# Decay differences by head on VectorE, magnitudes dropped on ScalarE, and the engines' work in a new order

### Which function is being tuned?

```python
h = x * rsqrt(mean(x * x) + EPS) * norm_w
proj = h @ in_proj_w.T                    # gate 8192, hBC 8192 + 2048, dt 128
hBC = silu(causal_conv(hBC, conv_w, conv_b))      # 4 taps
dt = softplus(dt + dt_bias)
A_cs = cumsum(-exp(A_log) * dt)           # by head, within a chunk
L[i, j] = exp(A_cs[i] - A_cs[j])          # for j <= i, else 0
Y_diag = ((C @ B.T) * L) @ (hid * dt)     # by head
y = Y_diag + Y_off + Dp * hid
yg = y * silu(gate)
y = yg * rsqrt(mean(yg * yg by group) + EPS) * gnorm_w
x1 = layernorm(x + x + y @ out_proj_w.T)
A_eff = sum_n lora_gate[n] * lora_A[n];  B_eff = sum_n lora_gate[n] * lora_B[n]
out = layernorm(x1 + x1 @ kernel + bias + x1 @ A_eff.T @ B_eff.T + shared pair)
```

### What does the change do?

VectorE now makes all decay differences, one head at a time: a subtraction of a per-partition value and a minimum with zero in one instruction of 128x128, 8 for each half of a group. The entries above the diagonal, which the minimum turns to zero before the exponential, are masked by the product that follows. ScalarE's magnitudes and GpSimd's differences are gone, and ScalarE's exponential waits for VectorE directly. The order of the work changes with it. At the start, the gate weights of tiles 4 to 7 are loaded earlier, the four gate tiles are computed before the turning of the decays, and the projection of tile 5 comes after the first two turned tiles. The first LoRA factor is summed by TensorE over four gated selectors (4 matmuls in place of 1) and no longer multiplied and added on GpSimd. Some splits of output weights come a tile earlier. At the end, the column sums of the last matrix are put in two parts, the second behind the last output projection.

```diff
@@ -324,13 +325,16 @@
             load_gate(3)
             load_tile(5)
             load_tile(6)
+            load_gate(4)
+            load_gate(5)
+            load_tile(7)
             sp.dma_start(la, lora_a).then_inc(s_la, 16)
-            load_tile(7)
+            load_gate(6)
+            load_gate(7)
+            load_tile(8)
             sp.dma_start(lb, lora_b).then_inc(s_lb, 16)
             sp.dma_start(ra[RANK:2 * RANK, :], lora_as).then_inc(s_lsh, 16)
             sp.dma_start(rb[RANK:2 * RANK, :], lora_bs).then_inc(s_lsh, 16)
-            for k in range(CT // 2, CT - 1):
-                load_gate(k)
             sp.wait_ge(s_cs, NC)
             sp.dma_start(cs_scr, pcs[:, OWN:]).then_inc(s_scr, 16)
             sp.wait_ge(s_ecs, 1)
@@ -341,14 +345,14 @@
             for g in range(NG):
                 for t in range(NT):
                     n = g * NT + t
-                    if 2 < n < NTILES + CT // 2 - 5:
+                    if 3 < n < NTILES + CT // 2 - 5:
                         load_tile(n + 5)
                     if n == 3:
                         sp.wait_ge(s_scr2, 16)
                         load_growth(0)
-                    if n == 4:
+                    if n == 6:
                         sp.dma_start(weff[:, :, :], ffn_w).then_inc(s_kern, 16)
-                    if t > 1 and n > 4:
+                    if t > 1 and n > 5:
                         load_gate(g * CT + t - 2 + GATE_LEAD)
                     if t == (6 if g == 0 else 3) and g < LAST:
                         load_decay(g + 1, 0)
...
+                ins = nc.tensor.matmul(bank[2][:, :], onesm[:, :], weff[:, k, :],
+                                       start=(k == 0), stop=(k == KD - 1))
+                if k == KD - 1:
+                    ins.then_inc(s_col, 1)
 
             def lora_factor(i):
                 pe.wait_ge(s_sel, 1)
-                pe.wait_ge(s_ladd, 2 * (i + 1))
-                need(pe, s_abc, i)
-                nc.tensor.matmul(bank[7][:, :], lsel, (la, lb)[i][:, 0, :], start=True, stop=True
-                                 ).then_inc(s_ab, 1)
+
+                if i == 0:
+                    pe.wait_ge(s_la, 16)
+                    for k in range(KD):
+                        ins = nc.tensor.matmul(bank[7][:, :], lsel[:, k, :], la[:, k, :],
+                                               start=(k == 0), stop=(k == KD - 1))
+                else:
+                    pe.wait_ge(s_ladd, 2)
+                    pe.wait_ge(s_abc, 1)
+                    ins = nc.tensor.matmul(bank[7][:, :], lone, lb[:, 0, :], start=True, stop=True)
+                ins.then_inc(s_ab, 1)
 
             def lora_product(k):
                 if k == 0:
@@ -574,13 +586,14 @@
             cross(0)
             project(3)
             project(4)
-            project(5)
+            for k in range(CT // 2, CT):
+                gate_tile(k)
+            lora_factor(0)
             turn_decays()
             turn_inputs()
             turn_hidden(0)
-            gate_tile(4)
             turn_hidden(1)
-            gate_tile(5)
+            project(5)
 
             for g in range(NG):
                 for t in range(6 if g == 0 else 0, NT):
@@ -597,13 +610,11 @@
                         form_own(2 * g)
                     if t > 1 and g > 0:
                         gate_tile(g * CT + t - 2)
-                    if n in (6, 7):
-                        gate_tile(n)
                     if n in (9, 10, 11, 12):
                         lora_product(n - 9)
                     project(n)
-                    if n in (6, 7):
-                        lora_factor(n - 6)
+                    if n == 8:
+                        lora_factor(1)
                     if g > 0 and t in (3, 5, 7):
                         project_out((g - 1) * NPAIR + (t - 3) // 2)
                     if g > 1 and t == 1:
@@ -622,13 +633,15 @@
             form_own(2 * LAST + 1, CT // 2 - 1, CT // 2)
             pe.wait_ge(sgd, 2 * NG)
             sum_squares(LAST - 1, gbank[:, 0:1]).then_inc(nrm, 1)
-            sum_columns()
             project_out(LAST * NPAIR + 1)
+            sum_columns(0)
+            sum_columns(1)
             project_out(LAST * NPAIR + 2)
-            project_out(LAST * NPAIR + 3, (0,))
             pe.wait_ge(nev, LAST)
             sum_last(gbank[:, 0:1])
-            project_out(LAST * NPAIR + 3, (1,))
+            project_out(LAST * NPAIR + 3)
+            sum_columns(2)
+            sum_columns(3)
 
             pe.wait_ge(accs, NG)
             for k in range(KD):
@@ -695,17 +708,9 @@
                 need(act, p4, a - 1)
                 nc.scalar.activation(sg[:, half(a)], gbank[:, :], ACT.Silu).then_inc(sgd, 1)
 
-            def magnitude(g, h):
-
-                if g == 0:
-                    act.wait_ge(dm0, h + 1)
-                else:
-                    act.wait_ge(dm, (g - 1) * 4 + 2 * (h + 1))
-                nc.scalar.activation(heads(g, h), heads(g, h), ACT.Abs).then_inc(dab, 1)
-
             def decay(g, h):
-                act.wait_ge(dab, 2 * g + h + 1)
-                nc.scalar.activation(heads(g, h), heads(g, h), ACT.Exp, scale=-1.0).then_inc(dex, 1)
+                act.wait_ge(dm, 2 * g + h + 1)
+                nc.scalar.activation(heads(g, h), heads(g, h), ACT.Exp).then_inc(dex, 1)
 
             def squares(a):
                 act.wait_ge(p4, a + 1)
@@ -769,7 +774,10 @@
                                      bias=tails[:, c:c + 1]).then_inc(s_dec, 1)
 
             conv_silu(3)
+            gate_silu(1)
             split_tile(7)
+            act.wait_ge(s_ab, 1)
+            nc.scalar.copy(ra[0:RANK, :], bank[7][0:RANK, :]).then_inc(s_abc, 1)
             conv_silu(4)
             conv_last(5)
 
@@ -787,48 +795,40 @@
                     conv_silu(n - 1)
                     if t == 3:
                         take_cross(g)
-                    if n in (7, 8):
-                        act.wait_ge(s_ab, n - 6)
-                        nc.scalar.copy((ra, rb)[n - 7][0:RANK, :], bank[7][0:RANK, :]).then_inc(s_abc, 1)
-                    if n == 6:
-                        magnitude(0, 0)
-                        magnitude(0, 1)
-                        decay(0, 0)
-                        decay(0, 1)
+                    if n == 9:
+                        act.wait_ge(s_ab, 2)
+                        nc.scalar.copy(rb[0:RANK, :], bank[7][0:RANK, :]).then_inc(s_abc, 1)
                     if t == 7 and 0 < g < LAST:
-                        magnitude(g + 1, 0)
-                    if t == 8 and 0 < g < LAST:
-                        magnitude(g + 1, 1)
                         decay(g + 1, 0)
                         decay(g + 1, 1)
-                    if n == NT:
-                        magnitude(1, 0)
                     if n == NT + 1:
-                        magnitude(1, 1)
                         decay(1, 0)
                         decay(1, 1)
                     if g > 0 and t in (1, 3, 5):
                         split_out((g - 1) * NPAIR + t // 2)
-                    if g > 0 and t == (7 if g == LAST else 9):
+                    if g > 0 and t == (7 if g == LAST else 8):
                         split_out(g * NPAIR - 1)
+                    if n == NTILES - 2:
+                        split_out(LAST * NPAIR)
                     if g > 0 and t == 5:
                         gate_silu(2 * g)
-                    if t == 9:
+                    if t == 9 and g > 0:
                         gate_silu(2 * g + 1)
-                    if n == NTILES - 1:
-                        split_out(LAST * NPAIR)
-                        split_tile(NTILES + 1)
-                        split_tile(NTILES + 2)
                     conv_last(n)
+                    if n == 6:
+                        decay(0, 0)
+                        decay(0, 1)
+            split_tile(NTILES + 1)
+            split_tile(NTILES + 2)
             conv_silu(NTILES - 1)
             split_out(LAST * NPAIR + 1)
             split_tile(NTILES + 3)
             y_hi(2 * LAST + 1)
             squares(2 * LAST + 1)
+            act.wait_ge(s_x1T, 1)
+            nc.scalar.copy(x1T.rearrange("p k t -> p (k t)"), bank[4][:, :]).then_inc(s_x1c, 1)
             act.wait_ge(s_col, 1)
             nc.scalar.copy(colsum, bank[2][:, :]).then_inc(s_colc, 1)
-            act.wait_ge(s_x1T, 1)
-            nc.scalar.copy(x1T.rearrange("p k t -> p (k t)"), bank[4][:, :]).then_inc(s_x1c, 1)
 
         @block.vector
         def _(dve):
@@ -869,12 +869,14 @@
                 V.tensor_tensor(cbm[:, :], bank[2 + g * TURNS % 2][:, OWN:], tri[:, :], ALU.mult
                                 ).then_inc(cbd, 1)
 
-            def difference(h):
-
-                dve.wait_ge(ld_dec[h], 16)
-                V.tensor_tensor(by_tile(heads(0, h)), by_tile(heads(0, h)),
-                                tmq[:, F_CS, h * HH:(h + 1) * HH].unsqueeze(2).to_broadcast([P, HH, P]),
```

(105 more changed lines are left out.)

### What did one profiled run look like?

The page is one execution under the profiler, slowest core; times in us unless marked ns, Lnnn a source line. Parts: engine busy times, 40 slices in busy tenths (PEclk is TensorE's granted clock), DMA queues, the critical chain, the costliest instruction groups (busy, mean ns, idle before and its releaser), DMA issues.

```text
span 485.6 us, 7694 instructions; the slowest of 8 cores (478.2 to 485.6 us)
## 1 busy us (share of the span) xinstructions
PE 452.4 (93%) x2705; PEld 373.9 (77%) x2705; DVE 346.0 (71%) x540; ACT 276.8 (57%) x448; POOL 274.7 (57%) x239
## 2 busy tenths in 40 slices
PE   7894899899989998999999998999999998999994
PEld 3683776678878887888878887888878887888761
DVE  2497778588667876786767767687678766786654
ACT  4555556754865458555855566644845586543610
POOL 5446865466456663468275745567356736665531
PEclk9797989999999999999999999999999999999998
DMA  7764980195236833495228823584348623572000
GB/s 206 237 209 99 279 302 25 47 267 186 89 126 201 196 129 113 149 241 194 86 88 235 238 91 109 163 250 131 88 144 240 213 86 100 133 221 80 2 22 22
DMA packets 39093, 73.27 MB, mean 151 GB/s; under 512 B 4144, under 2 KB 12736, under 8 KB 38672
## 3 DMA queue, kind: packets, MB, share of 16 engines
q1 hardware_dynamic: 38640, 72.18, 49.9%
q10 hardware_dynamic: 288, 0.52, 0.4%
q0 software_dynamic: 128, 0.09, 0.2%
HBM read 72.38 MB, written 0.39 MB: 150 GB/s over the span
## 4 chain that ended last, share of the span: by engine, by line
PE 56%; ACT 16%; DVE 16%; issue 5%; DMA 4%; SPq 1%; POOL 1%; POOLq 0%; ACTq 0%; DVEq 0%
PE bank L375 11%; PE bank L377 11%; PE bank L376 11%; DVE conv L846 10%; PE bank L445 8%; PE bank L459 5%; ACT conv L673 4%; PE bank L432 4%; DMA wgt<-w_gate 3%; ACT conv L686 2%; ACT dec L708 2%; ACT woh L659 2%; PE bank L472 2%; ACT ygh L722 1%; DVE gy L981 1%
## 5 line engine op out<-in xcount | busy, mean ns | idle before, releaser
L846 DVE SCALAR_TENSOR_TENSOR conv<-bank,ctab,conv 128x511 f32<-128x511 f32 (+3 forms) x240 | 169.9, 708 | 103.6 <-ACT conv L673 97.9
L1111 POOL TENSOR_TENSOR wcl<-rawc,wch 128x512 fp32r<-128x512 f32 x77 | 99.8, 1297 | 60.8 <-ACT wch L653 60.8
L375 PE MATMUL bank<-hTh,wch 128*128 128x512 f32 x292 | 123.9, 424 | 8.0 <-DVE conv L846 6.3
L377 PE MATMUL bank<-hTh,wcl 128*128 128x512 f32 x292 | 117.2, 402 | 0.0
L376 PE MATMUL bank<-hTl,wch 128*128 128x512 f32 x292 | 117.2, 401 | 0.0
L1125 POOL TENSOR_SCALAR dT<-conv,ctab 128x128 f32<-128x128 f32 x64 | 49.0, 765 | 98.9 <-ACT conv L686 98.4
L686 ACT ACTIVATE conv<-conv 128x512 f32<-128x512 f32 x64 | 40.5, 632 | 93.7 <-DVE conv L846 93.6
L673 ACT ACTIVATE conv<-bank,ctab 128x512 f32<-128x512 f32 x80 | 59.3, 741 | 52.4 <-PE bank L377 52.0
L1117 POOL TENSOR_TENSOR wol<-rawo,woh 128x1024 fp32r<-128x1024 f32 x30 | 71.5, 2384 | 24.2 <-ACT woh L659 24.2
L375 PEld LDWEIGHTS bank<-hTh,wch 128*128 128x128 f32 x292 | 56.6, 194 | 21.7 <-DVE conv L846 7.0
L445 PE MATMUL bank<-hTo,wgt 128*128 128x128 f32 x512 | 69.6, 281 | 2.5 <-DMA wgt<-w_gate 2.4
(11 more groups left out here) (126 smaller groups left out, 522.9 us busy)
## 6 DMA issues: line engine op xcount, KB each, us to landing
rawc<-w_tiles SPq DMA_DIRECT2D x73, 256.0 KB, 4.0
wgt<-w_gate SPq DMA_DIRECT2D x64, 256.0 KB, 3.3
rawo<-w_out SPq DMA_DIRECT2D x30, 512.0 KB, 4.3
dec<-cs_scr SPq DMA_DIRECT2D x16, 512.0 KB, 6.2
ecsb<-ecs_scr SPq DMA_DIRECT2D x16, 256.0 KB, 5.7
wcc<-w_c SPq DMA_DIRECT2D x8, 256.0 KB, 6.2
lab<-lora_a SPq DMA_DIRECT2D x1, 1024.0 KB, 6.1
lab<-lora_b SPq DMA_DIRECT2D x1, 1024.0 KB, 8.2
```

The costliest lines, as they stand in the source:

```text
L375: nc.tensor.matmul(out_, wh, xh, start=first, stop=False)
L377: return nc.tensor.matmul(out_, wl, xh, start=False, stop=last)
L846: V.scalar_tensor_tensor(out=o, in0=i, scalar=tab(g, w + TAPS - 1 - s), in1=o, op0=ALU.mult, op1=ALU.add).then_inc(done, 1)
L1111: G.tensor_tensor(wcl[:, i % NW].rearrange("p k n -> p (k n)"), rawc[:, i % NRAW, :], wch[:, i % NW].rearrange("p k n -> p (k n)").bitcast ...
```

### How long did it take before?

| what | before |
|---|---|
| times of the kernel, 3 runs | 485.9, 497.59, 498.98 us (median 497.59) |
| the profiled execution: its time, span of its slowest core | 487.57 us, 485.6 us |
| busy share of TensorE, VectorE, ScalarE, GpSimd | 93%, 71%, 57%, 57% |
| 0 to 20 us: TensorE busy, granted clock | 14.77 us, 0.84 |
| 20 to 40 us | 17.07 us, 0.99 |
| 40 to 60 us | 15.61 us, 0.83 |
| 60 to 80 us | 18.24 us, 0.91 |
| 200 to 240 us: TensorE, VectorE, ScalarE, GpSimd busy | 40.00, 30.17, 23.62, 23.62 us |
| 280 to 320 us: the same | 38.65, 28.62, 25.91, 21.52 us |
| 460 to 486 us: TensorE busy, granted clock | 18.18 us, 0.90 |
| magnitudes (line 704), exponentials (line 708), 16 each | median 1.04, 1.05 us |
| differences on GpSimd (line 1133) | 28 of median 1.04 us |
| differences on VectorE (line 875) | 2, of 1.22 and 2.33 us |

### What was predicted before the run?

The prediction took TensorE to bound the kernel and summed 5 us (start), 1.7 us (end) and 1 us (middle) to about 8 us off 487: 479 us, range 473 to 489; slower by over 2% had a chance of 0.08.

### Faster or slower?

Slower: a run takes 6.5% more time than it did.

The changed kernel took 518.5 us (median of four runs, 517.91 to 518.98), against 485.9 and 487.87 us before (487.57 us in the profiled execution). The ratio is 1.065, 95% interval 1.061 to 1.069: slower by 6.5%, about 31 us. The runs of before near 498 us are of a slower state of the chip and are left out of the ratio.

The account below looks back on a forecast made before the run.

Parts of the forecast that it names:

- VectorE's added work: Middle: about 128 small instructions at 0.17 us, 22 us less 3.5 us, so 19 us, hidden in VectorE's free time.
- The strongest way to the other side: Eight small instructions ahead of the taps, twice a group, delay silu and TensorE: 14 x 1.4 us lost, about 498 us.
- The start gives back 5 us: Before tile 5, gate tiles and LoRA factor fill TensorE's 6.3 us gap; the 2.4 us weights' wait goes: 4 to 6 us.
- The end gives 1.7 us: At the end, half of the 3.5 us column sums move into TensorE's 1.7 us standstill before the last turning: 1.7 us.
- ScalarE's relief gives 1 us: Middle: ScalarE loses 16 x 1.04 us of work, giving 1 us of TensorE's 9.0 us of waits for ScalarE.

### Why was the prediction wrong?

The main cause: VectorE's small subtractions, which read and write SBUF alone and come with one value per partition, stand still while a GpSimd instruction with two inputs (a subtraction or an addition) that has started runs, for as long as that takes. This was so for all 19 of the 128 that took over 1 us. Eight of them take 1.68 us when GpSimd is held back, and 4.88 us when its instructions of 2.38 and 1.29 us fall on them; the longest single one took 2,435 ns against a median of 282. They stand ahead of the taps, so the taps, the silu and TensorE come later in every group: 58.1 us for a group in place of 53.2. With two waits added that make GpSimd come second, and no instruction changed, the kernel took 492.6 in place of 518.5 us. With a one-source reduction of the same size in place of each subtraction, which isn't held, it took 489.0 us.

The Trainium skill, page SBUF — State Buffer, section Who interferes with whom, says that VectorE in a two-port mode, which a subtraction by a scalar can enter, shares a port pair with GpSimd, and that whoever issues first holds it for the whole instruction. The trace agrees: the subtraction that began at 175.78 us took 2,426 ns, behind a GpSimd instruction of 2.38 us that had begun at 175.75, and where GpSimd was made to come second none was held. No run shows the mode itself. The same section of the Trainium skill says that a reduction never contends on trn2; here 128 of them took 281 ns at most beside running GpSimd work.

Step by step:

- *VectorE's added work, 22 us for 128 instructions at 0.17 us each, less 3.5 us for two wide differences that go, is hidden in free time.* This is the step that failed. The free price was somewhat low: eight in 1.68 us are 0.21 us each, 27 us for all. But in the changed kernel they were busy for 55.2 us. The prediction priced the instruction as if VectorE ran alone, and took free time on average for free time at this place. The page before had the warning: the two wide subtractions of group 0, of one form on one engine, took 1.22 and 2.33 us. The long one, from 54.61 to 56.94 us, had GpSimd's subtraction for the weights beside it until 55.85 us.
- *The strongest way to the other side: 1.4 us twice a group, about 498 us.* The mechanism (late taps, late silu, TensorE waiting) was the right one, and TensorE's waits for the silu rose from 9.0 to 29.2 us. The size was off, as it left the holding out. Without holding, the small instructions cost almost nothing: with a reduction in place of each the kernel took 489.0 us, and a group 53.7 us in place of 53.2.
- *The start gives back 5 us.* This failed too, and with its sign. The 6.3 us wait for taps and the 2.4 us wait for weights did go, but waits of 4.1, 3.3 and 2.4 us came between 52 and 77 us, and the first tile of the second group began 4.7 us later than before (ScalarE's last tap at 88.6 and 83.9 us). With the new order alone (differences and magnitudes made as before), which took 487.5 us against 487.3, it began 3.5 us later. There, at 56 to 62 us, TensorE waits for a silu that stands behind the first decays on ScalarE (busy 2.63 of 6 us, where it was 3.63), and the granted clock is then 0.50 from 62 to 70 us and 0.80 from 70 to 82, where it was 0.84 and 1.00. The prediction counted the gap that is filled, and not the next one, which the earlier work runs into.
- *The end gives 1.7 us.* From the taps of the last tile to the end of the span it was 485.6 - 456.5 = 29.1 us before and 516.7 - 490.0 = 26.7 us after: 2.4 us. This term was sound, and small. The last group, from its first tile to its last, also became 1.6 us shorter, so that the end gave 3.9 us in all and made up for the start with the new order alone.
- *ScalarE's relief gives 1 us.* No run shows it by itself. ScalarE's busy time fell from 276.8 to 261.6 us and bought nothing that can be seen: the kernel with the reductions has this relief as well, and is no faster than the one before.

### What carries over to other kernels?

Before work is moved from GpSimd to VectorE, look at what GpSimd still does at the same place: a short VectorE instruction can cost a whole GpSimd instruction, and several in a row can be hit one after another. If one group of instructions has a median of 0.28 us and a longest of 2.4 us, set the other engine's timeline beside it. Where the two must overlap, a wait that makes the long instruction come second, or a form that isn't held, is worth more than a shorter instruction.

### What did the runs show of the hardware?

- GpSimd is held as well, when VectorE has begun first. GpSimd's multiplication of 128x128 by one value per partition took 604 ns at its median in the kernel before. In the changed kernel it took 1,437 ns where it began 0.25 us after a VectorE product of two SBUF tiles (1.21 us), as the lines below show, and 801 to 814 ns beside the small subtractions. GpSimd's subtraction for the projection's weights took up to 1,706 ns in the kernel before, where one of VectorE's wide differences was under way, against a median of 1,288.

```profile
183.16 1.21 DVE L885 TENSOR_TENSOR dec<-dec,cbm 128x1024 f32<-128x1024 f32 x1
```

```profile
183.41 1.44 POOL L1131 TENSOR_SCALAR dT<-conv,ctab 128x128 f32<-128x128 f32 x1 [4.04 <-ACT conv L699]
```

- GpSimd's short multiplication did not hold the small subtractions for its length: beside it the longest of them took 395 ns in the changed kernel. The GpSimd instructions that held them all have two inputs and took 1.26 us or more; no run tells whether their form or their length makes the difference.
- It depends on the form. The taps, which read PSUM and SBUF, took 752 ns at most in the kernel before, and their mean was 708 ns before and 707 after. The addition of two SBUF tiles (128x512) took 692 ns when free and 2,729 ns at most in the changed kernel, where GpSimd's subtraction for the output weights had been moved to its tile. In the kernel with the reductions this addition took up to 2,727 ns too, and the time was 489.0 us: there this holding cost little, although the taps of a tile stand behind it as well; why is left open.
- A VectorE reduction of 128x128x1 and a subtraction with minimum of 128x128 cost the same when free: medians of 276 and 282 ns.
- With the new order alone, TensorE was busy for 2.63 us between 56 and 62 us, at a granted clock of 0.92. From 62 to 70 us it was busy for 6.12 of 8 us, and the granted clock was 0.50, the lower of its two levels (1.2 of 2.4 GHz).
